# An attention layer on eight cores: score bias in natural key order, V rows permuted, output projection as two 64-row products

### Which function is being tuned?

```python
# x: 1 x 2048 x 128, H = 16 heads, D = 64
q, k, v = split(x @ qkv_w.T)                      # each H x 2048 x 64
q, k = rope(q, cos, sin), rope(k, cos, sin)
scores = einsum('bhqd,bhkd->bhqk', q, k) / sqrt(D)
kb = -max(bias_p, 0.01) * log1p(max(bias_a, 0.01) * abs(pos[None, :] - pos[:, None]))
attn = softmax(scores + kb, axis=-1)
out = einsum('bhqk,bhkd->bhqd', attn, v) -> 2048 x (H * D)
x = layernorm(x + out @ out_w.T)
x = layernorm(x + x @ sign(weight).T)
```

### What does the change do?

The bias reads scores and distances in natural key order and writes prob contiguously. The move is the same, so partition 4k+g of pT now holds key 512g+32j+k; V is projected from a copy of xT with its columns in that order, which GpSimd makes once. K of pairs 1 to 7 streams the same copy with a stride of four elements. O of both heads goes into one 128x128 buffer by one copy on ScalarE; the output projection is two products of 64 rows, each into a bank of its own, and O jobs take two turns of the three banks. There are three pT buffers where there were four, and three rot buffers where there were two. At the start ScalarE copies the turned value weights before the logarithms of the distances.

```diff
-TURNS = 4
+TURNS = 3
-        xT = sb("xT", [P, S])
+        xT = sb("xT", [P, NB, 32, 4])
-        rot = [sb(f"rot{b}", [P, 2, HEXT]) for b in range(ROTS)]
+        rot = [sb(f"rot{b}", [P, 2, HEXT]) for b in range(KBUFS)]
-        o_sum = [sb(f"o_sum{b}", [P, 2, P]) for b in range(2)]
+        o_sum = [sb(f"o_sum{b}", [P, P]) for b in range(2)]
+        xT_first = prob_all[:, at:at + S]
...
             if u >= 3:
-                jobs.append(("O", u - 3))
+                jobs += [("O", u - 3, t) for t in range(2)]
...
         def _(pool):
-            for b in range(2):
-                nc.gpsimd.memset(o_sum[b][:], 0.0).then_inc(zeroed, 1)
+            pool.wait_ge(xT_in, 16)
+            nc.gpsimd.tensor_copy(xT[:], xT_first.rearrange("p (g j k) -> p j k g", g=4, k=32)).then_inc(xT_laid, 1)
...
-                        mm = nc.tensor.matmul(bank[:, P * j:P * j + P], xT[:, P * b:P * b + P], wvT[:, cols],
+                        mm = nc.tensor.matmul(bank[:, P * j:P * j + P], xT[:, b].rearrange("p k g -> p (k g)"), wvT[:, cols],
                                               start=True, stop=True)
...
-                        mm = nc.tensor.matmul(bank, w, xT[:, W * job[2]:W * job[2] + W], start=True, stop=True)
+                        keys = (xT[:, :, :, job[2]].rearrange("p j k -> p (j k)") if pair
+                                else xT_first[:, W * job[2]:W * job[2] + W])
+                        mm = nc.tensor.matmul(bank, w, keys, start=True, stop=True)
...
             def project_out(u):
-                bank = bank_of(("O", u))
-                pe.wait_ge(o_top, u + 1)
-                pe.wait_ge(o_bottom, u + 1)
-                bank_free(pe, ("O", u))
+                pe.wait_ge(o_out, u + 1)
...
                 for t in range(2):
-                    mm = nc.tensor.matmul(bank[:, DM * t:DM * t + DM], o_sum[u % 2][:, t], wo[:, u // 2, :],
+                    bank_free(pe, ("O", u, t))
+                for t in range(2):
+                    rows = slice(D * t, D * t + D)
+                    mm = nc.tensor.matmul(bank_of(("O", u, t))[:, 0:DM], o_sum[u % 2][rows, :], wo[rows, u // 2, :],
                                           start=True, stop=True)
...
-                keys = "p (n g) -> p n g"
-                out = prob[c % PROBS].rearrange("p (g n) -> p n g", g=4)[:, 256 * half:256 * half + 256]
-                vec.tensor_tensor_reduce(out,
-                                         sc_ps[:, 2 * t:2 * t + 2].rearrange("p a b -> p (a b)").rearrange(keys, g=4),
-                                         toe[:, 2 * half + t][:, P * qt:P * qt + HALF][:, ::-1].rearrange(keys, g=4),
+                vec.tensor_tensor_reduce(prob[c % PROBS][:, HALF * half:HALF * half + HALF],
+                                         sc_ps[:, 2 * t:2 * t + 2].rearrange("p a b -> p (a b)"),
+                                         toe[:, 2 * half + t][:, P * qt:P * qt + HALF][:, ::-1],
...
-            def copy_bottom(u):
-                dve.wait_ge(pv_done, u + 1)
...
-                vec.tensor_copy(o_sum[u % 2][D:P, 1], o_ps[D:P, 0:P]).then_inc(o_bottom, 1)
...
-            def copy_top(u):
+            def copy_output(u):
                 act.wait_ge(pv_done, u + 1)
...
-                sca.activation(o_sum[u % 2][0:D, 0], o_ps[0:D, 0:P], ACT.Copy).then_inc(o_top, 1)
+                sca.activation(o_sum[u % 2][:], o_ps[:, 0:P], ACT.Copy).then_inc(o_out, 1)
...
+            for job in values_turned:
+                project_in(job)
             sca.preload_act_table_set("natural_log_exp_and_others")
...
-            for half in range(2):
-                for t in range(2):
-                    log_distance(0, half, t)
-            for job in values_turned:
-                project_in(job)
+            for t in range(2):
+                log_distance(0, 0, t)
+            for t in range(2):
+                log_distance(0, 1, t)
```

More of the change, by code:

```diff
@@ L47 @@
 KBUFS = 3
-ROTS = 2
 VBUFS = 2
 PROBS = 5
-TURNS = 4
+TURNS = 3
 BANKS = 3
@@ L96, in layer @@
         xqT = sb("xqT", [P, Q])
+        raw = [sb(f"raw{b}", [P, 2, HEXT]) for b in range(KBUFS)]
+        rot = [sb(f"rot{b}", [P, 2, HEXT]) for b in range(KBUFS)]
         v = sb("v", [P, VBUFS, NB, P])
@@ L99, in layer @@
         sin_t, cos_t = rope_t[:, 0], rope_t[:, 1]
-        raw = [sb(f"raw{b}", [P, 2, HEXT]) for b in range(KBUFS)]
-        rot = [sb(f"rot{b}", [P, 2, HEXT]) for b in range(ROTS)]
         dist = sb("dist", [P, REACH])
@@ L131, in layer @@
         pick_sin = prob_all[:, at + 4 * P:at + 8 * P].rearrange("p (b r f) -> p b r f", b=4, r=4)
-        wv = pT[3][0:D].rearrange("p i j q -> p (i j q)").rearrange("p (h c) -> p h c", h=H)
+        at += 8 * P
+        xT_first = prob_all[:, at:at + S]
+        wv = pT[2][0:D].rearrange("p i j q -> p (i j q)").rearrange("p (h c) -> p h c", h=H)
         end = rope_t[:, 0].rearrange("p h w -> p (h w)")
@@ L153, in layer @@
             sem(n) for n in ("sin_spread", "cos_spread", "q_spread", "sin_out", "cos_out", "q_out"))
-        params, logs, zeroed = sem("params"), sem("logs"), sem("zeroed")
-        rot_in = [[sem(f"rot_in{b}_{n}") for n in range(2)] for b in range(ROTS)]
-        first_added, rope_step, k_turned = sem("first_added"), sem("rope_step"), sem("k_turned")
+        params, logs, xT_laid = sem("params"), sem("logs"), sem("xT_laid")
+        rot_in = [[sem(f"rot_in{b}_{n}") for n in range(2)] for b in range(KBUFS)]
+        first_added = sem("first_added")
+        rope_step, k_turned = sem("rope_step"), sem("k_turned")
         proj_done, proj_out = sem("proj_done"), sem("proj_out")
@@ L159, in layer @@
         squares, moved = sem("squares"), [sem(f"moved{b}") for b in range(PROBS)]
-        pv_done, o_top, o_bottom = sem("pv_done"), sem("o_top"), sem("o_bottom")
+        pv_done, o_out = sem("pv_done"), sem("o_out")
         out_done, inv_done, y_added = sem("out_done"), sem("inv_done"), sem("y_added")
@@ L188, in bank_free @@
                 if jobs[n][0] == "O":
-                    eng.wait_ge(y_added, 2 * jobs[n][1] + 2)
+                    eng.wait_ge(y_added, 2 * jobs[n][1] + jobs[n][2] + 1)
                 else:
@@ L232, in rotate @@
                 sp.wait_ge(proj_out, projected(pair, half))
[L233 to L237, removed]
+                b = pair % KBUFS
                 for r in range(4):
@@ L240, in rotate @@
                     sp.dma_start(rot[b][32 * r:32 * r + 32, half],
-                                 raw[k][32 * src:32 * src + 32, half]).then_inc(rot_in[b][half], 16)
+                                 raw[b][32 * src:32 * src + 32, half]).then_inc(rot_in[b][half], 16)
             def move(u, t):
@@ L246, in move @@
                 sp.wait_ge(squares, c + 1)
-                if c == 3:
+                if c == TURNS - 1:
                     sp.wait_ge(proj_out, order[("T", 1)] + 1)
@@ L276, in _, with turn, add @@
         def _(pool):
-            for b in range(2):
-                nc.gpsimd.memset(o_sum[b][:], 0.0).then_inc(zeroed, 1)
+            pool.wait_ge(xT_in, 16)
+            nc.gpsimd.tensor_copy(xT[:], xT_first.rearrange("p (g j k) -> p j k g", g=4, k=32)).then_inc(xT_laid, 1)
             steps = [0]
+            def turn(pair, half):
+                b = pair % KBUFS
+                r, t = raw[b][:, half], rot[b][:, half]
+                pool.wait_ge(rot_in[b][half], 64 * ((pair - 1) // KBUFS + 1 if b else pair // KBUFS))
+                nc.gpsimd.tensor_tensor(r, r, cos_t[:, half], ALU.mult).then_inc(rope_step, 1)
+                nc.gpsimd.tensor_tensor(t, t, sin_t[:, half], ALU.mult).then_inc(rope_step, 1)
+                steps[0] += 2
+            def add(pair, half):
+                b = pair % KBUFS
+                r, t = raw[b][:, half], rot[b][:, half]
+                pool.wait_ge(rope_step, steps[0])
+                nc.gpsimd.tensor_tensor(r, r, t, ALU.add).then_inc(k_turned, 1)
             pool.wait_ge(first_added, 2)
@@ L286, in _ @@
             for pair in range(1, NPAIR):
-                for half in range(2):
[L288 to L295, removed]
+                turn(pair, 0)
+                add(pair, 0)
+                turn(pair, 1)
+                add(pair, 1)
         @block.tensor
@@ L324, in score @@
                 pair, qt = u // 2, u % 2
-                k = raw[pair % KBUFS]
+                b = pair % KBUFS
                 if pair:
@@ L336, in score @@
                         rows = slice(D * t, D * t + D)
-                        mm = nc.tensor.matmul(sc_ps[:, 2 * t + cc], k[rows, qt, HALF:HEXT],
-                                              k[rows, half, W * cc:W * cc + W], start=True, stop=True)
+                        mm = nc.tensor.matmul(sc_ps[:, 2 * t + cc], raw[b][rows, qt, HALF:HEXT],
+                                              raw[b][rows, half, W * cc:W * cc + W], start=True, stop=True)
                 mm.then_inc(scored, 1)
@@ L347, in times_v @@
                 if u:
```

(41 more changed lines are left out.)

### Where does the old version spend its time?

How to read it: one execution, slowest core, us unless ns; L and a number is a source line. 1 busy time by engine, 2 the same in 40 slices (tenths; PEclk the granted TensorE clock), 3 DMA queues, 4 the chain that set the end, 5 groups by cost and what they waited for, 6 DMA issues and landing times.

```text
span 314.2 us, 4570 instructions; the slowest of 8 cores (307.6 to 314.2 us)
## 1 busy us (share of the span) xinstructions
PE 253.4 (81%) x1744; PEld 166.7 (53%) x1744; DVE 237.5 (76%) x271; ACT 159.6 (51%) x207; POOL 111.0 (35%) x48
## 2 busy tenths in 40 slices
PE   0499585949999999999999999996999599600771
PEld 0155322713677577567746774774677277500761
DVE  3826915677799899988998998999899989940224
ACT  2164935686567465935684675658167453500021
POOL 0000009999793089119805940883000000000000
PEclk9999877966888888888888888888788668855686
DMA  4595041467976887689768869976757665688000
GB/s 108 160 270 120 0 106 47 102 183 162 208 182 141 212 222 164 144 201 227 185 146 218 206 137 212 215 171 137 184 130 170 141 136 134 136 180 228 1 2 17
DMA packets 24549, 47.47 MB, mean 151 GB/s; under 512 B 3600, under 2 KB 5520, under 8 KB 24208
## 3 DMA queue, kind: packets, MB, share of 16 engines
q1 hardware_dynamic: 24240, 45.87, 62.0%
q10 hardware_dynamic: 288, 1.31, 1.3%
HBM read 5.23 MB, written 0.13 MB: 17 GB/s over the span
## 4 chain that ended last, share of the span: by engine, by line
PE 74%; issue 13%; DVE 5%; DMA 3%; ACT 3%; DVEq 0%; SPq 0%; ACTq 0%
PE sc_ps L337 24%; PE o_ps L353 20%; PE pj_ps L309 11%; PE pj_ps L320 11%; PE pj_ps L365 3%; DVE prob_t L510 3%; PE sc_ps L382 2%; DMA xT_t<-xT 2%; PE pj_ps L318 2%; ACT toe_t L644 1%; DMA prob_t<-positions 1%; PE o_ps L387 1%; ACT L693 0%; DVE rope_t_t L583 0%; DVE neg_max_t L510 0%
## 5 line engine op out<-in xcount | busy, mean ns | idle before, releaser
L653 ACT ACTIVATE prob_t<-prob_t,neg_max_t 128x2048 f32<-128x2048 f32 x32 | 64.1, 2002 | 60.5 <-DVE neg_max_t L510 60.5
L337 PE MATMUL sc_ps<-raw_t 64*128 64x512 f32 x256 | 81.0, 759 | 15.9 <-DVE neg_max_t L510 9.2
L510 DVE CUSTOM_DVE_ANT_0 prob_t<-sc_ps,toe_t,neg_max_h_t 128x1024 f32<-128x1024 f32 x32 | 65.7, 2130 | 24.5 <-PE sc_ps L337 15.6
L353 PEld LDWEIGHTS o_ps<-pT_t,v_t 128*64 128x64 f32 x1024 | 67.4, 158 | 15.3 <-issue 15.1
L520 DVE STREAM_TRANSPOSE prob_t<-prob_t 128x2048 f32<-128x2048 f32 x32 | 73.8, 2309 | 0.0
L291 POOL TENSOR_TENSOR raw_t<-raw_t,rope_t_t 128x1152 f32<-128x1152 f32 x14 | 37.1, 2647 | 101.9 <-DMA rot_t<-raw_t 101.9
L353 PE MATMUL o_ps<-pT_t,v_t 128*64 128x128 f32 x1024 | 71.8, 309 | 0.8 <-issue 0.8
L510 DVE CUSTOM_DVE_ANT_0 prob_t<-sc_ps,toe_t,p_all_t 128x1024 f32<-128x1024 f32 x32 | 62.5, 2027 | 8.2 <-PE sc_ps L337 7.1
L337 PEld LDWEIGHTS sc_ps<-raw_t 64*128 64x128 f32 x256 | 28.3, 226 | 44.0 <-issue 42.0
L644 ACT ACTIVATE toe_t<-dist_t,a_all_t 128x1152 f32<-128x1152 f32 x32 | 38.1, 1244 | 0.0
L309 PEld LDWEIGHTS pj_ps<-wvT_t,xT_t 128*128 128x128 f32 x256 | 34.4, 220 | 7.0 <-issue 7.0
(11 more groups left out here) (67 smaller groups left out, 110.5 us busy)
## 6 DMA issues: line engine op xcount, KB each, us to landing
pT_t<-prob_t SPq DMA_DIRECT2D x128, 256.0 KB, 4.5
rot_t<-raw_t SPq DMA_DIRECT2D x56, 144.0 KB, 3.4
dist_t<-distances SPq DMA_DIRECT2D x1, 1088.0 KB, 8.3
xT_t<-xT ACTq DMA_DIRECT2D x1, 1024.0 KB, 6.8
pT_t<-wv SPq DMA_DIRECT2D x1, 512.0 KB, 10.3
wk_t<-wkT SPq DMA_DIRECT2D x1, 512.0 KB, 10.8
wq_t<-wqT SPq DMA_DIRECT2D x1, 512.0 KB, 11.1
wo_t<-wo SPq DMA_DIRECT2D x2, 256.0 KB, 11.9
```

What stands on the lines that cost most here:

```text
L337: mm = nc.tensor.matmul(sc_ps[:, 2 * t + cc], k[rows, qt, HALF:HEXT], k[rows, half, W * cc:W * cc + W], start=True, stop=True)
L353: mm = nc.tensor.matmul(o_ps[D * t:D * t + D, 0:P], v[:, pair % VBUFS, b, D * t:D * t + D], pT[(2 * u + t) % TURNS][:, :, b, :], start=(b ...
L510: vec.tensor_tensor_reduce(out, sc_ps[:, 2 * t:2 * t + 2].rearrange("p a b -> p (a b)").rearrange(keys, g=4), toe[:, 2 * half + t][:, P * ...
L653: sca.activation(prob[c % PROBS], prob[c % PROBS], ACT.Exp, bias=neg_max[:, c % 4:c % 4 + 1], scale=-1.0, accum_out=row_sum[:, u % RING, t ...
```

### What were the times without the change?

| | before |
|---|---|
| time, median of 3 runs | 312.99 us (311.82 to 313.99) |
| the profiled execution: time, span of its slowest core | 316.13 us, 314.2 us |
| spans of all cores | 307.6 to 314.2 us |
| PE, PEld busy | 253.4 us (81%), 166.7 us (53%) |
| DVE busy | 237.5 us (76%) |
| ACT busy | 159.6 us (51%) |
| POOL busy | 111.0 us (35%) |
| DMA queue q1 | 45.87 MB, 62.0% of 16 engines |
| chain that ended last | PE 74%, issue 13%, DVE 5%, DMA 3%, ACT 3% |
| costliest lines of the chain | L337 24%, L353 20%, L309 11%, L320 11%, L365 3% |

### Faster or slower?

New time over old: 0.9684, so faster.

| | before | after |
|---|---|---|
| time, median | 313.49 us (4 runs) | 303.85 us (4 runs) |
| ratio, 95% interval | | 0.9684 (0.9593 to 0.9775) |
| slowest core's span in the profile | 314.2 us | 301.3 us |
| granted clock of the cores, mean over the span | 0.793 to 0.830 | 0.925 to 0.946 |
| DVE busy | 237.5 us | 192.0 us |

A forecast was written before the change was run, and what follows sets the result against it. TensorE was taken to set the pace between 90 and 210 us. Output projection 3.5, bias 3.6, end 4 and start 1.5 us sum to 12.6 us: 300 us after 313, with a range of 291 to 309.

The forecast's parts named there:

- The bias is held by its stride: Bias on VectorE: 2.0 us for 1024 elements, blamed on the stride of four; about 1.25 us expected in natural order.
- four places where TensorE has nothing else to do: Waits for the bias before score groups, units 1, 2, 12 and 14: 1.5 us each, 6 us, counted as 3.6 us.
- The rival: K projection streaming xT with a stride of four: 4.20 us group doubled seven times, 29 us more, about 330 us; slower: 0.12.
- The output projection: Output projection on TensorE: two 64-row products side by side save 0.27 us in each of about 13 units, 3.5 us.
- The end: Last units: O copied on ScalarE, not behind the weight load; three pT buffers limit this; 4 of 1.20 + 5.30 us saved.
- Value weights ahead of the logarithms: Kernel start: copying the turned value weights before the logarithms frees banks, about 1.5 us.

### Why the prediction held, and which of its steps did not

The forecast was 300 us (291 to 309) as a sum of four gains, 12.6 us in all; measured were 303.85 us, 9.6 us less than before. The main cause of the gain is the bias operation, which reads scores and distances in natural key order where it had a stride of four elements: it takes 1.28 us where it took 2.03 us. With the strided bias put back alone the changed kernel took 319.81 us, 14 to 16 us more, and with the bias in natural order alone the kernel before went from 312.7 to 297.3 and 297.8 us. The K projection, which streams x with a stride of four in the changed kernel, gave 6.5 to 8.6 us of that back (with K contiguous the changed kernel took 297.34 us). The total came out near the forecast partly by luck: the bias gave some 11 us more than its term of the sum, the strided K took back 6.5 to 8.6 us that the sum didn't hold, and the terms of the end and the start came out 2.4 and 2.6 us short.

- **The bias is held by its stride and falls to about 1.25 us.** Right: 1.28 us. The comparison that carried it was an operation of two inputs on contiguous elements, 1.36 us for 1152. The Trainium skill, "SBUF — State Buffer", section "Door 1: The DMA port swizzle", says that SBUF is read in lines of 16 bytes and that "each access that crosses to a new line pays a penalty"; a stride of four fp32 elements crosses one at every element. The trace agrees, with 2.03 against 1.28 us; the scores, which lie in PSUM, were strided too, and no run tells the operands apart.
- **The shorter bias pays only at four places where TensorE has nothing else to do, 1.5 us each, 3.6 us after a weight of 0.6.** This is the step that failed. The shorter bias gave 14 to 16 us, in every stage: in the profiled execution with the bias strided again, units 0 to 2 took 6.3 us more, units 3 to 10 3.9 us and the stretch from unit 11 to the last transpose 8.7 us. That last stretch was VectorE's in the kernel before: it was busy for 70.1 us of 74.4 there, and TensorE for 58.7. For units 3 to 10 I read a chain full of TensorE as proof that VectorE had slack. But a pair of bias operations (4.2 us) and the product with V beside it (4.4 us at a granted clock of 0.81) ended together, so the clock and the bias were two limits at the same height. When the clock rose to 1.0, the product took 3.6 to 3.7 us, and a bias of 2.0 us would have held the scores; the short one didn't. The sum left the clock where it was. It rose from a mean of 0.79 to 0.83 to one of 0.93 to 0.95.
- **The rival: the strided K product doubles its 4.20 us group seven times, 29 us, and the kernel ends at 330 us.** The mechanism was real, but the prediction gave it a chance of 0.12 and no place in the sum. A product of 512 columns takes 1078 ns, against 592 contiguous at full clock, and the group 7.20 us. The price was wrong: it is 6.5 to 8.6 us in the changed kernel and 12 us in the kernel before (326.89 us with that edit alone). Two things soften it. In the kernel before, the clock rose with the edit from 0.81 to 1.00 between 90 and 210 us; cores of about the same mean clock differ by 19 us (321 against 302). In the changed kernel the moves of the probabilities seem to hold two units at about 28 us after the first units, whatever K takes, and 7.0 us are lost in units 0 to 2. The stride was the same evidence that I used for the bias, so it deserved a place in the sum and not only among the rivals.
- **The output projection falls from 0.53 to 0.27 us, 3.5 us in all.** Right per unit, not shown in the total. The row of the chain fell to 0.42 us only, but the scores behind the projection start while it still runs and their row is shorter too. At a granted clock of 0.81 the two rows together take 2.85 us in the old form and 2.59 in the new one, 0.26 us less; at full clock they take 2.37 us (the kernel before with the bias in natural order) and 2.14. No run has the old form in the changed kernel, so whether 3.5 us reached the total stays open; units 3 to 10 fell by 1.7 us for all causes together.
- **The end: the copy on ScalarE frees the product with V, having three pT buffers where there were four takes part of it back, 4 us net.** Right in both mechanisms, but mis-sized: the end, from the last transpose on, fell from 35.6 to 34.0 us, 1.6 us where 4 were forecast. With four buffers in the changed kernel it is 29.5 us, and with four buffers and half the copy back on VectorE 34.8. So the copy's place is worth about 5 us, and the missing buffer took 4.5 of them.
- **Value weights ahead of the logarithms, 1.5 us.** Not seen: unit 0's first bias starts at 36.4 us where it started at 35.3. GpSimd's copy of xT (4.09 us) runs beside VectorE's reduction of the angles, and one operation of that reduction took 4.16 us where its like takes 0.76; the first sine, which needs its result, starts at 17.4 us in the median of the cores where it started at 16.0. In the Trainium skill, "SBUF — State Buffer", section "Who interferes with whom", a VectorE instruction with two SBUF inputs contends with a GpSimd instruction that reads SBUF; the trace agrees, with that 4.16 us beside the 4.09 us copy.

The clock is a part of the gain beside the bias. In the kernel before, cores with a mean clock near 0.91 ended about 8 us before those near 0.82 (302 against 311 us in the medians of one run, 303 against 309 in another). With the clock held, at a mean of 0.895 to 0.925, the bias in natural order brought the cores of the kernel before from 302.7 to 292.5 us in the medians, and in the changed kernel, at 1.00 between 90 and 210 us with either bias, it was worth 14 to 16 us. What stays open is why the clock is higher after the change. It was higher with the short bias alone (0.896 to 0.930) and with the strided K alone (0.901 to 0.922 in the profiled executions), and no run separates the load on TensorE from other causes.

### What carries over to other kernels?

A layout that makes one engine's stream contiguous and another's strided is a trade: price both streams from a contiguous operation of the same kind, and look for the arrangement in which only an operand that is read once, or loaded as weights, carries the stride. Before calling an engine off the critical path, lay its work beside the work that it overlaps, group by group; if the two end within some tenths of a microsecond, both are limits there, and a change of either alone (or of the clock) shortens that stretch little. Do this for every stage: here VectorE was the fuller engine from unit 11 on, though the share over the whole span was higher for TensorE. At the end of a kernel, look at what an in-order engine waits for ahead of the work that is needed next.

### What did the runs show of the hardware?

- A TensorE product that streams 512 fp32 columns with a stride of 16 bytes took 1078 ns, and 592 ns contiguous, both at a granted clock of 1.0 (2.4 GHz). At 0.5 (1.2 GHz) it took 1079 ns strided and 1061 contiguous, so the stride cost almost nothing there. The same stride on VectorE took the bias from 1.28 to 2.03 us per 1024 elements.
- Between 90 and 210 us the kernel before had TensorE busy for 119.1 of 120 us at a clock of 0.81, a value between the two levels of 1.2 and 2.4 GHz that stayed the same in every cut of 2 us; with K strided it had 111.0 us busy and a clock of 1.00. A busy TensorE alone doesn't tell the clock: in the kernel with K contiguous, between 92 and 112 us, core 0 was busy for 20.00 of 20 us at 1.00 and core 4 for 20.00 us at 0.81. The Trainium skill, "TensorE: Matmul & The Clock Gate", section "What's actually happening", tells of a default state that is throttled and of activity that releases it, with 1.2 and 2.4 GHz as its two states. After the pause at the end that is what one sees: between 280 and 290 us the clock of the changed kernel was 0.50, and the product with V took 5.36 us where it took 3.71. The 0.81 is neither state. The Trainium skill, "TensorE: Matmul & The Clock Gate", section "Seeing it yourself", tells of a third: a peak-current limiter "takes the whole die" to 13/16 of the clock. The value agrees (13/16 is 0.8125). The extent doesn't: with K contiguous, cores 4 and 5 stood at 0.81 and cores 6 and 7 of the same die at 1.00 between 92 and 112 us, and the measurement decides.
- A faster TensorE doesn't shorten a unit whose moves are not there: in the kernel with K contiguous, between 90 and 210 us, the core at 0.92 paused 12.1 us before the product with V and the core at 0.81 0.4 us, and both ended within 2 us of each other.
